# Ranks computed inside the linear-attention loop, and a softmax-attention loop unrolled and reordered

### What is the reference?

```python
# branch 1: linear attention, 8 heads of 16, second-order Taylor features of q and k
q, k = second_taylor_expansion(q * dh ** -0.5), second_taylor_expansion(k)
out = (q @ (k.T @ v)) / maximum(q @ k.sum(), EPS)          # per batch and head
attn = out @ w_out
# branch 2: "fast feedforward": a token walks 8 levels of a binary tree and uses one of 256 small leaves
def _fff(x, nw, nb, w1, b1, w2, b2, act):
    node = 0
    for _ in range(8):
        node = 2 * node + 1 + ((x @ nw[node] + nb[node]) > 0)
    leaf = node - 255
    return act(x @ w1[leaf] + b1[leaf]) @ w2[leaf] + b2[leaf]
q, k, v = _fff(xn, tree q, relu), _fff(xn, tree k, relu), _fff(xn, tree v, relu)
y = xn + softmax(q @ k.T / sqrt(128)) @ v                   # per batch
ffn = y + _fff(y, tree f, gelu)
```

### Which lines change?

Counting: a batch is now counted by three adds (two tile pairs at once, then their sum, then the running total per batch) and not by four chained adds of tiles; GpSimd counts six batches and VectorE the last two. The prefix is kept per batch, so a rank takes three more matmuls. Ranks of the q, k, v trees are made inside the linear attention of batch 0, copied by ScalarE to memory (the place of the q tree's first weights, whose load now waits for all destinations), and turned into destinations by VectorE, two batches in each of the linear-attention batches 1 to 4. The layer-norm statistics are made per half of the tokens. The order of TensorE's work in the linear attention is shifted. The softmax attention is unrolled: the first two scores of the next batch are made inside a batch, the transposes of y come later, q's scaled copy and one of VectorE's two copies of transposed weights go to ScalarE.

```diff
+    def count_batch(step, oh, pre, batch, engine, w):
+        half = TPB // 2
+        pairs, both = tile_sums[:, 0:half, 0:w], tile_sums[:, half, 0:w]
+        step(engine.tensor_tensor(pairs, oh[:, bass.ds(batch * TPB, half), :], oh[:, bass.ds(batch * TPB + half, half), :],
+                                  ALU.add))
+        step(engine.tensor_tensor(both, pairs[:, 0, :], pairs[:, 1, :], ALU.add))
+        step(engine.tensor_tensor(pre[:, bass.ds(batch + 1, 1), :].rearrange("p n g -> p (n g)"),
+                                  pre[:, bass.ds(batch, 1), :].rearrange("p n g -> p (n g)"), both, ALU.add))
...
 SyncE
+            sp.wait_ge(s["dest_ready"], BATCH)
             sp.dma_start(w1_v, w1[0], max_dma_last_dim=8192).then_inc(w_in[0], 16)
...
 GpSimd
-            with pool.Fori(0, BATCH) as it:
-                count["turn"] = it
-                pool.wait_ge(s["onehot"], it + 1)
-                count_earlier(step, onehot, prefix, it, nc.gpsimd)
+            for n in range(POOL_COUNTS):
+                pool.wait_ge(s["onehot"], n + 1)
+                count_batch(step, onehot, prefix, n, nc.gpsimd, QKV * GROUPS)
...
 VectorE
+            def pick(n):
+                dve.wait_ge(two["picked"][n % 2], n // 2 + 1)
+                dve.wait_ge(s["dest_ready"], n)
+                mine = slice(n * TPB, (n + 1) * TPB)
+                step(V.tensor_tensor(picked[:, :, :], ranks[:, mine, :], onehot[:, mine, :], ALU.mult))
+                V.tensor_reduce(dest[:, mine, :], picked[:, :, :].rearrange("p t (r g) -> p t r g", r=QKV), AXIS.X,
+                                    ALU.add).then_inc(s["dest_ready"], 1)
...
             place(step, QKV, onehot, dest, "")
-            with dve.Fori(0, BATCH // 2) as it:
-                for b in range(2):
-                    slots_of(step, QKV, onehot, dest, "", it, b)
...
             def taylor(i, first=False, last=False):
...
+                add_constant(i, 0)
+                if 1 <= i <= BATCH // 2:
+                    pick(2 * i - 2)
+                    pick(2 * i - 1)
                 if not first:
                     add_to_x(i - 1)
-                add_constant(i, 0)
                 if not last:
                     query_products(dve, V, i + 1)
                 add_constant(i, 1)
...
 ScalarE
                 for n in range(2 * CHUNKS):
                     features_back(i, n)
-                    if n == 2:
+                    if first and not last and n % 2 == 1 and n < BATCH:
+                        ranks_back(n - 1)
+                        ranks_back(n)
+                    if n == 3:
                         state_back(i)
...
+            def ranks_back(n):
+                act.wait_ge(two["rank"][n % 2], n // 2 + 1)
+                A.copy(ranks[:, n * TPB:(n + 1) * TPB, :].rearrange("p t g -> p (t g)"), bank(6 + n % 2, TPB * NODES)).then_inc(
+                    two["picked"][n % 2], 1)
...
+            def queries_and_keys_back(n):
                 act.wait_ge(s["a_tr"], n + 1)
+                A.activation(qT[n % 2], bank(0), ACT.Copy, scale=float(D) ** -0.5).then_inc(s["a_qT"], 1)
+                A.copy(kT[n % 2], bank(1)).then_inc(s["a_kT"], 1)
...
 TensorE
+            def rank(trees, oh, pre, f, it, b):
...
+                T.matmul(to, before[:, :], oh[:, mine, :], start=False, stop=False)
+                for apart in range(1, TPB):
+                    T.matmul(to[:, apart:TPB, :], ones_bf[:, :], oh[:, bass.ds((it * 2 + b) * TPB, TPB - apart), :],
+                             start=False, stop=False)
+                T.matmul(to, ones_bf[:, :], pre[:, bass.ds(it * 2 + b, 1), :].broadcast_to([P, TPB, w]), start=False,
+                         stop=True).then_inc(two["rank" + f][b], 1)
...
             def taylor(i, first=False, last=False):
...
-                if not first:
-                    sums_back(i - 1)
                 for n in range(2 * CHUNKS):
                     features_t(i, n, last)
-                    if n == 2:
+                    if n == 0 and not first:
+                        sums_back(i - 1)
+                    if first and not last and n % 2 == 1 and n < BATCH:
+                        for b in range(2):
+                            rank(QKV, onehot, prefix, "", n // 2, b)
+                    if n == 3:
                         state_t(i)
                     if n == 5:
-                        if not first:
-                            attn_t(i - 1)
                         sums(i, 0, 0)
                     if n == 6:
                         sums(i, 0, 1)
                     if n == 7 and not first:
-                        project(i - 1)
+                        attn_t(i - 1)
                 if not last:
                     queries(i + 1)
+                if not first:
+                    project(i - 1)
...
-            pe.wait_ge(s["dest_ready"], BATCH)
             taylor(0, first=True)
...
+            def softmax(n):
+                score(n, 2)
                 weights_t(n, 0)
+                if n > 0:
+                    y_t(n - 1)
+                score(n, 3)
                 weights_t(n, 1)
...
+                values(n, 0)
+                weights_t(n, 2)
+                if n + 1 < BATCH:
+                    score(n + 1, 0)
+                values(n, 1)
+                weights_t(n, 3)
+                if n + 1 < BATCH:
+                    score(n + 1, 1)
+                if n > 0:
+                    route_y(n - 1)
+                values(n, 2)
+                values(n, 3)
+                if n + 2 < BATCH:
+                    queries_and_keys_t(n + 2)
```

More of the change, by code:

```diff
@@ L174, in build @@
     zeros = cut(ZERO_COLS)
+    ranks = weights(0)[0][:, 0:TILES * QKV * GROUPS].rearrange("p (t g) -> p t g", t=TILES)
     xT = [weights(0)[1][:, n * SEQ:(n + 1) * SEQ] for n in range(EARLY)] + [xT_late[:, :]]
@@ L323, in products @@
         last.then_inc(signal, 1)
[L325 to L329, removed]
+    COUNT_STEPS = 3
+    POOL_COUNTS = BATCH - 2
+    def count_batch(step, oh, pre, batch, engine, w):
[6 more added lines that the diff above has]
+                                  pre[:, bass.ds(batch, 1), :].rearrange("p n g -> p (n g)"), both, ALU.add))
     with nc.Block() as block:
@@ L552, in _ @@
                     last = V.bn_stats(moments[:, t, :], x_all[:, t, :])
[L553 to L565, removed]
@@ L580, in _, with variances @@
[L580 to L583, removed]
+                step(last)
+            def variances(half):
+                h = slice(half * TILES // 2, (half + 1) * TILES // 2)
+                V.tensor_tensor(stat["sum"][:, h], moments[:, h, 1], moments[:, h, 4], ALU.add)
+                V.tensor_tensor(stat["within"][:, h], moments[:, h, 2], moments[:, h, 5], ALU.add)
+                step(V.tensor_tensor(stat["diff"][:, h], moments[:, h, 1], moments[:, h, 4], ALU.subtract))
+                V.tensor_scalar_mul(stat["mean"][:, h], stat["sum"][:, h], 0.5)
+                step(V.tensor_tensor(stat["diff2"][:, h], stat["diff"][:, h], stat["diff"][:, h], ALU.mult))
+                step(V.scalar_tensor_tensor(stat["ss"][:, h], stat["diff2"][:, h], float(D) / 4, stat["within"][:, h], ALU.mult,
+                                            ALU.add))
+                V.tensor_scalar(stat["vareps"][:, h], stat["ss"][:, h], 1.0 / D, EPS, ALU.mult, ALU.add).then_inc(
+                    s["var_ready"], 1)
+                step(V.tensor_scalar_mul(stat["var"][:, h], stat["ss"][:, h], 1.0 / D))
@@ L597, in root_bits, with count_groups @@
                     two["r_bits"][b], 1)
-            LEAD = 4
-            for n in range(LEAD):
-                normalise(n)
-            dve.wait_ge(s["turns_ready"], 1)
-            for n in range(BATCH):
+            def count_groups(n):
+                dve.wait_ge(s["onehot"], n + 1)
+                count_batch(step, onehot, prefix, n, V, QKV * GROUPS)
+            moments_of(0)
+            variances(0)
+            layer_norm_sums(0)
+            deviations(0)
+            scales(0)
+            dve.wait_ge(s["consts"], CONSTS)
+            dve.wait_ge(s["root_in"], 64)
+            V.tensor_scalar_mul(limit[:, :], limit[:, :], -1.0)
+            V.tensor_copy(turns_bf[:, :], turns_raw[:, :]).then_inc(s["turns_ready"], 1)
+            normalise(0)
+            normalise(1)
+            moments_of(1)
+            variances(1)
+            dve.wait_ge(s["turns_ready"], 1)
+            root_bits(0)
+            layer_norm_sums(1)
+            normalise(2)
+            deviations(1)
+            normalise(3)
+            scales(1)
+            root_bits(1)
+            normalise(4)
+            root_bits(2)
+            normalise(5)
+            root_bits(3)
+            normalise(6)
+            root_bits(4)
+            normalise(7)
+            for n in range(5, BATCH):
                 root_bits(n)
-                if n + LEAD < BATCH:
-                    normalise(n + LEAD)
             dve.wait_ge(s["attn_w_in"], 48)
```

(145 more changed lines are left out.)

163 lines of the change are left out of this document (73 added, 90 removed).

### What did one profiled run look like?

One profiled execution on the slowest core, in us unless ns is written; L12 is line 12 of the kernel. 1 busy time (PEld: TensorE's weight loads), 2 busy tenths in 40 slices (PEclk: granted clock), 3 DMA queues, 4 the chain that ended last, 5 costly groups with the idle time before them and its releaser, 6 DMA issues.

```text
span 700.3 us, 15258 instructions
## 1 busy us (share of the span) xinstructions
PE 543.8 (78%) x4382; PEld 443.8 (63%) x4382; DVE 407.6 (58%) x1254; ACT 260.9 (37%) x657; POOL 370.8 (53%) x449
## 2 busy tenths in 40 slices
PE   0726788998877699987999997999967770978760
PEld 0411566676765699986999995777746540867650
DVE  6817867777852466664666673576766410556550
ACT  0430355556532245542555454553522120322210
POOL 7257877777702600067744004777445574377773
PEclk9975799999998799999999999999988575899985
DMA  8996155444541955579766553222103633544500
GB/s 269 380 350 207 36 127 119 105 108 107 128 151 19 275 181 138 145 199 320 196 184 171 136 155 90 53 82 81 30 0 111 240 106 114 147 127 131 136 13 0
DMA packets 98899, 99.27 MB, mean 142 GB/s; under 512 B 10101, under 2 KB 83346, under 8 KB 98048
## 3 DMA queue, kind: packets, MB, share of 16 engines
q1 hardware_dynamic: 51696, 46.96, 22.0%
q0 software_dynamic: 13648, 30.32, 14.4%
q10 hardware_dynamic: 33504, 21.27, 12.2%
HBM read 49.85 MB, written 48.58 MB: 141 GB/s over the span
## 4 chain that ended last, share of the span: by engine, by line
PE 52%; DVE 14%; issue 10%; DMA 9%; POOL 7%; ACT 4%; DVEq 1%; POOLq 1%; SPq 0%; ACTq 0%
PE psum L1350 9%; PE psum L1383 8%; DMA rows<-slots 5%; DVE arena L321 5%; PE psum L1332 4%; PE psum L1243 4%; POOL slots_f L517 4%; PE psum L1365 3%; POOL out L524 2%; PE psum L1433 2%; PE psum L1252 2%; PE psum L1226 2%; PE psum L1349 2%; PE psum L1382 2%; PE psum L1449 2%
## 5 line engine op out<-in xcount | busy, mean ns | idle before, releaser
L457 POOL DMA_INDIRECT slots<-token_rows,dest x96 | 105.3, 1097 | 30.4 <-issue 28.9
L1350 PE MATMUL psum<-arena,leaf_place 128*128 x504 | 119.1, 322 | 0.0
L1383 PE MATMUL psum<-arena,leaf_place 128*128 x504 | 113.5, 309 | 0.0
L461 POOL DMA_INDIRECT sort_then_gather<-sorted_out,dest x64 | 60.8, 950 | 74.4 <-DMA sorted_out<-leaf_place 47.4
L1332 PE MATMUL psum<-eye,rows 128*128 128x128 f32 x252 | 71.6, 291 | 30.7 <-DMA rows<-slots_f 18.0
L1350 PEld LDWEIGHTS psum<-arena,leaf_place 128*128 128x128 f32 x504 | 81.4, 203 | 3.7
L524 POOL DMA_INDIRECT out<-leaf_place,arena x63 | 61.7, 980 | 40.4 <-DVE leaf_place L781 23.3
L1383 PEld LDWEIGHTS psum<-arena,leaf_place 128*128 128x128 f32 x504 | 78.6, 197 | 3.9
L321 DVE TENSOR_TENSOR arena<-arena 128x480 f32<-128x480 f32 (+14 forms) x210 | 72.3, 423 | 11.7 <-ACT arena L955 10.9
L1382 PE MATMUL psum<-arena,leafT 72*128 x252 | 56.8, 225 | 20.8 <-issue 18.1
L1365 PE MATMUL psum<-eye,leaf_place 128*128 128x128 f32 x252 | 69.5, 279 | 0.0
(11 more groups left out here) (207 smaller groups left out, 1166.4 us busy)
## 6 DMA issues: line engine op xcount, KB each, us to landing
slots<-arena SPq DMA_DIRECT2D x3, 4032.0 KB, 25.6
rows<-slots SPq DMA_DIRECT2D x63, 192.0 KB
sorted_out<-leaf_place ACTq DMA_DIRECT2D x63, 192.0 KB
slots_f<-unused_row ACTq DMA_DIRECT2D x6, 1349.2 KB
arena<-in_w SPq DMA_DIRECT2D x2, 2176.0 KB, 22.8
arena<-in_w POOLq DMA_DIRECT2D x16, 272.0 KB, 6.7
arena<-in_w SPq DMA_DIRECT2D x2, 2048.0 KB, 10.9
arena<-in_w POOLq DMA_DIRECT2D x16, 256.0 KB, 6.9
```

The lines of the kernel that those rows point to most:

```text
L457: pool.indirect_dma_start(slots[r], bass.IndirectOffsetOnAxis(ap=dest[:, t, r:r + 1], axis=0), xn_all[:, t, :], None).then_inc(scattered[r ...
L461: pool.indirect_dma_start(to, None, sorted_out[r], bass.IndirectOffsetOnAxis(ap=at[:, tile, r % QKV:r % QKV + 1], axis=0)).then_inc(done, 16)
L1350: last = T.matmul(to, rowsT[b][:, t * P:(t + 1) * P], w1_v[:, bass.ds(g * COLS, COLS)], start=False, stop=True)
L1383: last = T.matmul(to, hidT[b][:, t * P:(t + 1) * P], w2_v[:, bass.ds(g * D, D)], start=False, stop=True)
```

### How long did it take before?

| what | value |
|---|---|
| median of three runs | 702.59 us |
| the profiled execution's own time | 701.97 us |
| its span in the profile | 700.3 us |
| TensorE matmul busy | 543.8 us (78%) |
| VectorE busy | 407.6 us (58%) |
| ScalarE busy | 260.9 us (37%) |
| GpSimd busy | 370.8 us (53%) |
| first product of the linear attention starts at | 68.14 us |
| linear attention of batches 1 to 5, each | 20.2 to 20.3 us |
| softmax attention of a middle batch | 11.7 to 11.9 us |

### What was expected?

Dependent steps were taken to bound the head, and TensorE's own work nearly both loops. Terms: 9 + 12 - 7 + 4 + 3 - 2 = 19 us off, to 684 us; 8 times in 10 between 673 and 693 us.

### Faster or slower?

Change in run time: -5.1%.

The changed kernel takes 666.89 us (median of four runs, 664.27 to 670.27) where the kernel before, in the runs beside it, takes 702.56 us: a ratio of 0.949, with an interval of 0.9441 to 0.9538, or 35.7 us less.

The account below looks back on a forecast made before the run.

Parts of the forecast that it names:

- Counting: Head: 18 of 32 adds stay on GpSimd, 13 of its 23 us; with two batches on VectorE, 9 us off.
- the slightly earlier start: Head, counting: adds begin slightly earlier than before; counted within the 9 us off, with no size of its own.
- Ranks out of the head: Head, wait until the linear attention begins at 68.14 us: placing ends near 56 us, so 12 us go.
- Ranks paid back in the first linear batch: First linear-attention batch: the ranks come back as TensorE and ScalarE work, 7 us by estimate.
- Six linear batches: Six later linear-attention batches: TensorE has 1.9 us to spare each; new order may win 0.7, together 4 us.
- The picks: Later linear-attention batches: the picks should fit into VectorE's 4.8 us of slack.
- Softmax: Softmax attention: TensorE's work is 11.31 of 11.70 us, so at most 0.4 us in each of eight batches, 3 us.
- with the edges at best: Softmax attention: the gain of 3 us becomes 4 us at best when its edges are included.
- The other side: Second tree: scatters end 50 to 60 us later; weights 25 us late would give about 709 us; slower by over 0.5%: 0.04.
- 2 were forecast: Second tree: a microsecond or two may be given back, entered in the sum as 2 us.

### Why was the prediction right in the head and too small in the two loops?

The forecast was 684 us, 19 us less than before; the kernel took 666.89 us, 35.7 us less, and the profiled execution 31.7 us less. Its direction held; two terms were far too small.

- **The main cause** of the measured outcome is that TensorE waits less in three stages of the profile: the linear attention starts 19.1 us earlier and pays 5.5 of it back, its six later batches take 10.2 us less, and the softmax attention takes 10.8 us less; the leaves of q, k and v give 4.3 us back. Two stages gained over 6 us more than forecast each, the six linear batches and softmax, together 14 us; the other stages came out 1.2 us worse than forecast.
- **Counting, forecast 9 us less, measured 7.4.** Counting ended at 43.70 us instead of 51.08. GpSimd's 18 adds took 12.6 us, as the forecast had them (13). But the slightly earlier start did not come, they began at 29.43 us instead of 28.05, and VectorE's two batches came 1.6 us behind GpSimd's and not beside them. The adds were no longer the only limit: GpSimd waits 0.72 us ahead of its last batch for that batch's groups.
- **Ranks out of the head, forecast 12 us less, measured 11.7.** The wait from the end of counting to the first product fell from 17.06 to 5.36 us.
- **Ranks paid back in the first linear batch, forecast 7 us, measured 5.5.** With ranks and picks alone put ahead of the linear attention the kernel took 677.35 us; the first product started 13.93 us later, the leaves 7.86 us later. So moving them is worth 8 to 10 us.
- **Six linear batches, forecast 4 us less, measured 10.2: mis-sized.** The step was "TensorE has 1.9 us to spare in each, the new order may win 0.7". It won 1.45 in a middle batch, 20.25 to 18.80 us. The wait had a name that the forecast didn't look up: TensorE's first transposes stood 1.32 us waiting for a VectorE step behind 15 products of features. The new order puts four other transposes ahead of them and the wait at this place is gone, with 0.46 us for ScalarE left. With the old order alone put back, a batch took 20.80 us, that wait 1.86, and the kernel 677.8 us. The last of the six batches gained 3.3 us, and up to 2 us of that may be the granted clock and not the order: its mean was 0.90 before and 0.96 after, and with the old order put back the same batch took 26.49 us at 1.00, the full clock, against 28.58 before.
- **The picks (the steps that turn ranks into destinations), taken to fit into VectorE's 4.8 us of slack a batch: right in the new order only.** Three batches with picks took 18.80 us, as did one without. With the old order put back, a pick stands right ahead of the 15 products that TensorE waits for in four batches, which took 20.8 us each; the one with none there took 20.17.
- **Softmax, forecast 3 us less, measured 10.8: the step that failed.** It was "TensorE is busy 11.31 of 11.70 us at the full granted clock, so at most 0.4 us a batch". Busy time was read as a floor. The records of matmuls overlap: three in a row before start at 503.37, 503.48 and 503.59 us and are 0.27 us long each, so a short pause behind one still counts as busy, and 77 matmuls at the same clock of 1.00 count 11.38 us before and 10.96 us after. What set the batch was partly a row of small dependent VectorE steps ahead of y. With three adds instead of four, in the old loop and order, that row took 1.66 us in place of 2.17 and a middle batch went from 11.81 to 11.31 us; unrolled it took 11.01; in the new order 10.96. The stage fell by 3.1 and 1.9 us in these two steps, from 119.1 to 116.0 and 114.1.
- **The other half of the softmax gain lay in a batch that the forecast didn't look at.** It read one middle batch, and allowed 4 us "with the edges at best". In the seventh batch before, a VectorE step of 0.18 us was held for 5.12 us while GpSimd multiplied features for the last linear batch, and TensorE waited 5.29 us. The change makes these keys later, so GpSimd's products start behind that place, and with the new order the stage goes from 114.1 to 108.3 us. With nothing but the keys put back early, another VectorE step was held for 9.27 us, the stage took 116.6 us and the kernel 678.27 us; of the stage's 8.3 us more, 2.15 us are another wait, for the copies of the keys. The old order with the keys late was not run, so what the order itself adds at the stage's end is not shown apart.
- **Two of VectorE's copies moved to ScalarE, which the forecast gave no term of their own:** they gave nothing. With both back on VectorE the kernel took 666.74 us.
- **The other side, weights of the second tree late by 25 us, did not come.** Its loads did start 21.5 us later, at 245.43 us, but TensorE waited for no weights in the leaves. They came barely in time: in four of the kernels made from the changed one, with the scatters as late, TensorE waited for them once, 0.2 to 2.7 us. The leaves lost 4.3 us where 2 were forecast. TensorE's waits for the sorted token rows came to 13.9 us there, against 11.9 before; that is 2 of the 4.3 us. With the ranks ahead of the linear attention, so that the scatters were done and the loads began at the leaves' very start, the leaves still took 207.9 us against 204.5 before, so late scatters aren't shown to be the reason. In the changed kernel and the six kernels made from it the leaves took 206.0 to 208.8 us with no pattern that the granted clock (0.93 to 0.97) explains; this stays open.

### What carries over to other kernels?

A busy share near one is not a bound on what a stage can give: look at the idle time ahead of each group of matmuls and at what VectorE or ScalarE does ahead of the releasing step, and move independent work of TensorE in front of the wait. Read the first and last turn of a loop by themselves, since the costliest wait may stand in only one of them. Where small VectorE steps lie on the path, an engine off the path can hold them: time its inputs so that its work falls elsewhere, and make chains of tiny steps shorter before moving larger copies to another engine.

### What did the hardware show that was not expected?

One small VectorE instruction was held through many GpSimd instructions, not one: 5.12 us before, 5.39 and 5.35 us in the two kernels with the old softmax order, and 9.27 us with the keys early, each time beside 15 products of about 0.66 us (9.85 / 15) that follow the gathers at once. The same four kernels make 15 more products later, behind a wait of 14.9 to 16.7 us, and there no such step took over 0.9 us. The Trainium skill, page "SBUF — State Buffer", section "SBUF: two separate sides", says that a VectorE instruction with two inputs in SBUF and a GpSimd instruction that reads SBUF take a shared pair of ports under an exclusive lock, that the one that starts first has it for the whole instruction and that the other is fully blocked. The steps of 0.78 to 0.92 us beside the changed kernel's products of 0.68 us (20.44 / 30) agree with a wait of about one product. The steps of 5.12 to 9.27 us do not: they lasted as long as 8 to 14 products, and the 9.27 us step even began 0.28 us ahead of the first; here the measurement decides. Why a step is let in between two products where GpSimd comes from a wait, and not where it comes from gathers, was not found.

The small dependent VectorE adds start 0.33 us apart inside the loop before (464.72, 465.07, 465.40 us) and 0.21 to 0.22 us apart unrolled (449.79, 450.01, 450.22 us), for the same 0.17 to 0.18 us of work each. The loop alone does not make the difference: in the loop with three adds the first two are 0.23 us apart and the third, which adds to the running total, follows 0.32 us later (445.48, 445.71, 446.03 us). What does was not found.
